# Graph attention, two layers: half a context ahead of the score unit of its position on TensorE

### What does this kernel compute?

```python
# layer 0: 8 heads of 16 columns
scores = jnp.einsum('bhqd,bhkd->bhqk', q, k) / jnp.sqrt(jnp.float32(d))
scores = jnp.where(mask, scores, jnp.float32(-1000000000.0))
w = jax.nn.softmax(scores, axis=-1)
ctx = jnp.einsum('bhqk,bhkd->bhqd', w, v)
...
return ctx @ Wo + bo
# layer 1: one head
e = f_i[:, :, None] + f_j[:, None, :]
e = jnp.where(e >= 0, e, ALPHA * e)
att = jax.nn.softmax(jnp.where(adj > 0, e, NEG), axis=2)
h_prime = jnp.einsum('bij,bjo->bio', att, h)
...
x = _layernorm(x + layer0(x), axis=-1)
x = _layernorm(x + layer1(x), axis=-1)
```

### What does the change do?

At each position TensorE's program runs the half context that falls there first and the score unit second; before, it was the unit first. Jobs still come behind both. The orders of the other engines, the buffers and the waits inside each piece stay as they are.

```diff
             for b in range(-1, B + 2):
                 for pos in range(UNITS):
+                    if at := context_at(b, pos, B):
+                        context(*at)
                     if 0 <= b < B:
                         unit(b, pos)
-                    if at := context_at(b, pos, B):
-                        context(*at)
                     for name, me in jobs_at(PE_AT, b, pos, B):
                         job(name, me)
```

### Where does the old version spend its time?

The page is one execution under the profiler, slowest core; times in us unless marked ns, Lnnn a source line. Parts: engine busy times, 40 slices in busy tenths (PEclk is TensorE's granted clock), DMA queues, the critical chain, the costliest instruction groups (busy, mean ns, idle before and its releaser), DMA issues.

```text
span 808.9 us, 27161 instructions
## 1 busy us (share of the span) xinstructions
PE 734.8 (91%) x11696; PEld 393.0 (49%) x11696; DVE 672.5 (83%) x1100; ACT 599.3 (74%) x734; POOL 129.4 (16%) x124
## 2 busy tenths in 40 slices
PE   5378988899999999999999999999999899999983
PEld 3222343344545446454555446454555446544873
DVE  3176848989989899799989999799989899898764
ACT  2188968899868896799958896789958797698020
POOL 6000200103010400014010310114010410221031
PEclk9589989999999999999999999999999999999997
DMA  7700760067103831074402831074302830000001
GB/s 149 160 24 4 182 135 2 3 165 125 29 2 101 140 68 41 2 183 68 88 9 84 156 67 41 3 179 76 88 5 85 154 63 19 29 2 16 14 14 42
DMA packets 41470, 56.97 MB, mean 70 GB/s; under 512 B 2561, under 2 KB 19714, under 8 KB 41346
## 3 DMA queue, kind: packets, MB, share of 16 engines
q1 hardware_dynamic: 32642, 38.41, 19.3%
q0 software_dynamic: 8704, 16.78, 13.1%
HBM read 55.05 MB, written 16.91 MB: 89 GB/s over the span
## 4 chain that ended last, share of the span: by engine, by line
PE 76%; issue 8%; DVE 7%; ACT 5%; POOLq 0%; DVEq 0%; POOL 0%; ACTq 0%
PE acc L481 24%; PE slot L439 14%; PE slot L527 13%; PE slot L451 10%; DVE weights L866 3%; ACT weights L652 2%; PE slot L554 2%; PE slot L578 2%; PE slot L568 2%; PE slot L592 2%; PE slot L538 2%; PE slot L600 1%; DVE atts L908 1%; ACT atts L676 1%; DVE atts L883 1%
## 5 line engine op out<-in xcount | busy, mean ns | idle before, releaser
L652 ACT ACTIVATE weights<-slot 128x1024 f32<-128x1024 f32 x512 | 487.4, 1042 | 115.8 <-PE slot L451 66.5
L866 DVE SCALAR_TENSOR_TENSOR weights<-mask,weights 128x1024 f32<-128x1024 bf16 x320 | 386.2, 1242 | 41.1 <-ACT weights L652 38.6
L481 PE MATMUL acc<-weights,vst 64*17 64x512 f32 x4096 | 294.5, 597 | 8.7 <-issue 6.3
L439 PE MATMUL slot<-qst,kst 49*32 49x512 f16 x4096 | 218.0, 386 | 26.1 <-issue 16.3
L439 PEld LDWEIGHTS slot<-qst,kst 49*32 49x32 f16 x4096 | 77.7, 92 | 164.1 <-issue 87.0
L451 PE MATMUL slot<-mask,same 64*32 64x512 bf16 x1536 | 132.0, 386 | 2.7 <-issue 2.7
L527 PEld LDWEIGHTS slot<-hst,atts 128*128 128x128 f32 x896 | 104.3, 191 | 34.5 <-ACT weights L652 18.4
L527 PE MATMUL slot<-hst,atts 128*128 128x129 f32 x896 | 112.9, 279 | 8.9 <-DVE atts L908 8.9
L451 PEld LDWEIGHTS slot<-mask,same 64*32 64x32 bf16 x1536 | 40.2, 91 | 95.6 <-PE slot L439 72.8
L883 DVE SCALAR_TENSOR_TENSOR atts<-turn,hst,mask 128x1024 f32<-128x1024 f32 x64 | 80.8, 1288 | 5.5 <-ACT turn L728 2.3
L800 POOL TENSOR_TENSOR rstd<-vareps,exponent 128x4 f32<-128x4 f32 (+1 forms) x24 | 40.8, 1701 | 265.3 <-DVE vareps L935 264.7
(11 more groups left out here) (124 smaller groups left out, 600.0 us busy)
## 6 DMA issues: line engine op xcount, KB each, us to landing
mask<-in_adjT POOLq DMA_DIRECT2D x32, 512.0 KB, 5.5
q_scratch<-atts SPq DMA_DIRECT2D x24, 256.0 KB
k_scratch<-atts SPq DMA_DIRECT2D x24, 256.0 KB
qst<-q_scratch SPq DMA_DIRECT2D x16, 384.0 KB
kst<-k_scratch SPq DMA_DIRECT2D x16, 384.0 KB
xT_sb<-in_xT SPq DMA_DIRECT2D x8, 512.0 KB, 4.1
x_sb<-in_x SPq DMA_DIRECT2D x8, 512.0 KB, 6.0
out<-x SPq DMA_DIRECT2D x16, 256.0 KB, 2.4
```

The costliest lines, as they stand in the source:

```text
L439: mm = pe.matmul(ps[VW * i:VW * (i + 1), j * HALF:(j + 1) * HALF], kst[b % 2][rows, p, keys], qst[b % 2][rows, p, cols], start=True, stop= ...
L481: mm = pe.matmul(acc[VW * i:VW * i + HD + 1, g * HALF:(g + 1) * HALF], vst[b % 2][rows, t, g * HG + i], weights_of(b, 4 * n + 2 * g + i // ...
L652: act.activation(to, ps[:], ACT.Exp, scale=SCALE / GROWN ** 2).then_inc(exp_done, 1)
L866: dve.scalar_tensor_tensor(out=to.rearrange("p (j n) -> p j n", j=2), in0=masks[b % 2][:, t, c * HALF:(c + 1) * HALF].unsqueeze(1).to_broa ...
```

### What were the times without the change?

| | |
|---|---|
| time, median of 3 (lowest to highest) | 806.86 us (804.32 to 813.14) |
| the profiled execution, its span | 810.66 us, 808.9 us |
| TensorE matmul busy | 734.8 us (91%) |
| VectorE busy | 672.5 us (83%) |
| ScalarE busy | 599.3 us (74%) |
| GpSimd busy | 129.4 us (16%) |
| chain that ended last | PE 76%, issue 8%, DVE 7%, ACT 5% |

### Did it help?

New time over old: 1.037, so slower.

The kernel with the change takes 836.07 us (median of 4 runs, 835.23 to 840.59), against 805.85 us of the kernel before beside it: a ratio of 1.037, interval 1.029 to 1.044. The prediction was 812 us with a range up to 827 us. The profiled execution spans 834.3 us, against 808.9 us, and the granted clock is the same (0.970 and 0.969).

A forecast was written before the change was run, and what follows sets the result against it. TensorE, busy 91% of the span, was taken to set the pace. New mask waits (0 to 5 us) and late even units (5 to 8 us), against at most 2.9 us covered, gave about 5 us more: 812 us, range 802 to 827.

The forecast's parts named there:

- TensorE sets the pace, and no work is added: Where the change acts, TensorE is busy 91% of the span, and the change adds and removes no work.
- few contexts wait for masks: Half contexts ahead of their units: most still find VectorE's masks made, with new waits of 0 to 5 us in all.
- The 0.4 us from which the prediction started: TensorE's waits for VectorE's masks in the kernel before, taken as small: 0.4 us.
- what a half context waits for: Each half context moved ahead loses 0.2 to 0.9 us of slack against the last mask of its four units.
- most of this is caught up: Even units reach ScalarE 0.87 us later; 0.3 to 0.5 us stays per stretch, two stretches in 8 batches: 5 to 8 us.
- The other side: Contexts cover waits for slots behind jobs and free the weight ring sooner: about 800 us; chance of over 1% faster 0.13.

### Why was the prediction wrong?

**The main cause.** The change costs 3.7% (836.07 against 805.85 us) because TensorE now does first what itself waits for ScalarE or can be done at any time, and second the score unit that ScalarE needs. The unit reaches ScalarE one half context, 0.87 us, later. Two waits of TensorE for ScalarE grow. Half contexts that begin acc anew wait for ScalarE's copies of the old acc: 2.0 us before, 13.9 us after. Where ScalarE has run dry behind a job, jobs and units wait for the slot that its late exponentials free: 3.6 us before, 10.2 us after. With the waits for masks (0 and 4.0 us) that is 22.5 us more, and the two profiled executions span 25.4 us more (834.3 and 808.9 us). With the exponential cut from 1.04 to 0.60 us per unit in both orders, the same change costs 0.9% (809.25 against 800.86 us), and the waits for slots are gone (0.3 us in the old order, 0.0 us in the new). ScalarE's share of the chain that ended last went from 5 to 14% with the full exponential and stays at 2% with the short one.

**Right: TensorE sets the pace, and no work is added.** Its matmuls are busy 734.8 us before and 741.1 us after.

**Right: few contexts wait for masks.** It was said that most half contexts would still find their masks made, with 0 to 5 us of new waits. By the ends of the masks in the traces these waits went from 0 to 4.0 us. The 0.4 us from which the prediction started was in fact a wait for a copy of acc: that half context starts 0.26 us behind the copy and 2.93 us behind its last mask.

**Wrong: what a half context waits for, the copies of acc put at nothing.** The prediction counted only masks. The half contexts at the positions 8 and 40 begin acc anew and need ScalarE's copies of it, and this term is the largest: 11.9 us more over the run. At position 8 the matmuls of unit 8 used to fill this wait; now TensorE stands idle for 0.74 us in each of six batches, and 2.83 us in another. At position 40 the wait is 0.63 us in six batches, since the copies end 0.6 us later, counted from unit 39. With only these two of 32 half contexts moved the kernel takes 817.62 us, 1.0% more (0.7 to 1.4%), but there the step over position 40 does not grow in the middle batches: that part comes only together with the lateness of ScalarE.

**Wrong: "most of this is caught up".** The prediction saw that even units come 0.87 us later, and that a half context now stands between a job and the next unit, but priced it at 5 to 8 us over the run, since ScalarE idled 115.8 us anyway. (Of these, 112.1 us were for TensorE: 66.5 us for units that TensorE masks, which is the figure it gave, and 45.6 us for the others.) The term was mis-sized: with only the nine half contexts behind jobs moved the kernel takes 821.59 us against 809.37 us, 1.4% or 12 us more. The idle time was counted as slack, but it lies *ahead* of a run of exponentials, and behind it ScalarE works without a gap (3.97 us for four) while TensorE is at most three slots ahead. A late start is then passed on, less what TensorE had to spare: 0.54 us from unit 13 to 15 and 0.52 us from 19 to 21 in each middle batch, and 0.1 to 0.2 us at many other places.

**The other side did not come.** The prediction's second outcome, about 800 us, had the context cover waits for slots behind jobs. It does the opposite: behind the unit it covered them, ahead of it it doesn't.

**What stays open.** Moving the 21 other half contexts costs 0.9% (0.5 to 1.3%), some 7.5 us, where its profiled execution is 2.5 us longer, 2.2 us of that in waits for masks. In its trace the steps of the middle batches grew by 1.45 us per batch outside units 43 to 49, and those three steps, which scatter from batch to batch in every kernel, gave most of it back; no run says why. That the order on the array itself costs something is not ruled out for this small part. The 0.9% that is left with the short exponential goes with waits for masks (4.2 us more) and copies of acc (2.2 us more), by the traces; no run takes either of them away.

### What carries over to other kernels?

Idle time of a downstream engine is slack only if it lies behind the work that is delayed; idle time that ends with "my input arrived" means that a later input moves everything behind it. In an engine's order, put first what feeds another engine, and second the work that nobody waits for: it then fills the time until the other engine gives a buffer back. When an order is changed, list for each moved piece all that it waits for (here masks and also copies of acc), and what stands behind it in the same queue and now shares that wait. The same holds for an experiment that moves only some of the pieces: with the second halves moved alone, each came one unit closer to its first half, and the wait between the two halves, 7.7 us before and 55.4 us then, made up most of a loss of 1.6%, one that the full change does not have. And where a piece waits for several things, look for the one that ended just before it started, and do not take the name in a view of waits for it.

### What did the runs show of the hardware?

The exponential of 1,024 columns takes 1,042 ns and that of 512 columns 597 ns, so 0.87 ns per column (445 / 512) and some 150 ns besides. The Trainium skill, "ScalarE: Activation LUTs", section "Step-by-step: what each stage is for", has 0.833 ns per element whatever the function; the trace is near it, a little above.

Not expected: with 43% less time per exponential (597 against 1,042 ns) the kernel in the old order gained only 1.0%. In that order TensorE waited only 3.6 us in all for slots that an exponential frees, so there was little to gain.
